# Self-attention gate on eight cores: a rebuilt opening (turning in f16, roots by block, two score tiles ahead of the flag, shifts by DMA, casts on GpSimd) and exponent sums added on VectorE

## The diff under test

The first two blocks are turned by f16 products of `xTh` and `xTl` with an identity, both parts on TensorE, and ScalarE copies both results out of PSUM; before, the f32 tokens were turned once, ScalarE cast the high part and VectorE subtracted the low one. Inverse roots are taken block by block for blocks 0 and 1, for blocks 2 and 3 on GpSimd, and for the rest after the flag. The first group starts with the block that was prepared first, and its two score tiles are issued ahead of the flag. The token sums of the last two blocks move from ahead of the flag to tiles 6 and 7. The transposing DMAs no longer wait for the flag. The skipped branch is written with loops on TensorE. TensorE turns the shifts of one block and DMAs those of the three others. Casts of blocks 4 to 7 to `xTh` go from ScalarE to GpSimd. Near the end VectorE adds the two copies of `zsum`, so that TensorE turns one, and the last two tiles' exponents, instead of the last one's, are summed straight from their f16 parts.

```diff
-    def turn(b):
-        for k in range(CH):
-            add("turn", b, None, k)
-
-    prepared = block_order(NB)
-    turn(prepared[0])
-    turn(prepared[1])
+    columns = [b for i in range(QB) for b in (i, QB + i)]
     for g in range((NT - QT) // GROUP):
-        for q, blk in enumerate(b for i in range(QB) for b in (i, QB + i)):
+        for blk in columns if g else block_order(NB):
...
+    BY_ACT = 3
...
+    Z_LATE = 2
     z_copy, z_prior, newest = {}, {}, {}
     for tile in by_v:
-        if tile.v == by_v[-1].v:
+        if tile.v >= len(by_v) - Z_LATE:
...

+        CHUNKS = [0, 1, 2, 4, 6, 8]
...
                 return 0
-            i = tile.o // GROUP + 4
-            return i if i < NB else 0
+            i = tile.o // GROUP + BY_ACT
+            return i if BY_ACT < i < NB else 0
...
-            wait_apart(sp, (shifts_final, 1))
             for i in range(2, NB):
                 n = prepared[i] * TPB
-                wait_apart(sp, (xTh_done, i + 1))
+                wait_apart(sp, cast(i))
                 sp.dma_start_transpose(xh[:, n:n + TPB].rearrange("p t k j -> p (t k) j"),
                                        xTh[:, n:n + TPB, :].rearrange("p t c -> p (t c)")).then_inc(xh_across[i - 2], 16)
+                if i - 1 < QB:
+                    wait_apart(sp, (wide_done, i))
+                    sp.dma_start_transpose(shift[:, cols(i - 1)].rearrange("p (t j) -> p t j", t=TPB),
+                                           s_wide[:, i - 1].rearrange("p t j -> p (t j)")).then_inc(shift_across[i - 2], 16)
                 wait_apart(sp, (xTl_done, i + 1))
                 sp.dma_start_transpose(xl[:, n:n + TPB].rearrange("p t k j -> p (t k) j"),
                                        xTl[:, n:n + TPB, :].rearrange("p t c -> p (t c)")).then_inc(xl_across[i - 2], 16)
@@ -431,11 +450,31 @@
             def power(n):

                 pool.wait_ge(ve_done, n + 1)
-                s = slice(2 * n * TPB, 2 * (n + 1) * TPB)
+                s = chunk(n)
...

+            def roots(n):
+
+                s, one = chunk(n), slice(CHUNKS[n] * TPB, (CHUNKS[n] + 1) * TPB)
+                pool.wait_ge(pow_done, n + 1)
+                nc.gpsimd.tensor_tensor(r1[:, s], r0[:, s], r0[:, s], ALU.mult).then_inc(pchain, 1)
+                nc.gpsimd.tensor_scalar(negm[:], mv[:, one, 0], -1.0, None, ALU.mult).then_inc(pchain, 1)
+                pool.wait_ge(pchain, 1)
+                nc.gpsimd.tensor_tensor(r2[:, s], r1[:, s], ve[:, s], ALU.mult).then_inc(pchain, 1)
+                pool.wait_ge(pchain, 3)
+                nc.gpsimd.tensor_scalar(r3[:, s], r2[:, s], -0.5 * 2 ** XS, 1.5 * 2 ** XS, ALU.mult, ALU.add).then_inc(pchain, 1)
+                pool.wait_ge(pchain, 4)
+                nc.gpsimd.tensor_tensor(rs[:, s], r3[:, s], r0[:, s], ALU.mult).then_inc(pchain, 1)
+                pool.wait_ge(pchain, 5)
+                nc.gpsimd.tensor_tensor(offset[:, one], negm[:], rs[:, one], ALU.mult).then_inc(rs_pool, 1)
+
+            def high_transposed(i):
+                wait_apart(pool, normalised(i))
+                n = prepared[i] * TPB
+                nc.gpsimd.tensor_copy(xTh[:, n:n + TPB, :], xTn[:, i % TURN_SLOTS]).then_inc(xTh_pool, 1)
+
             def low_transposed(i):
-                wait_apart(pool, (xTh_done, i + 1))
+                wait_apart(pool, cast(i))
                 n = prepared[i] * TPB
                 nc.gpsimd.tensor_tensor(xTl[:, n:n + TPB, :], xTn[:, i % TURN_SLOTS], xTh[:, n:n + TPB, :], ALU.subtract
...
             power(2)
+            roots(2)
+            low_transposed(1)
             power(3)
-            low_transposed(1)
             low_transposed(2)
+            power(4)
             low_transposed(3)
-            for tile in tiles[TURNED:]:
+            for tile in tiles:
                 if tile.v in z_copy:
                     add_sums(tile)
                 if prepares(tile):
+                    if prepares(tile) >= ACT_CASTS:
+                        high_transposed(prepares(tile))
                     low_transposed(prepares(tile))
...
-                act.wait_ge(rs_done, 1)
...
             def high_transposed(i):
                 act.wait_ge(*normalised(i))
                 n = prepared[i] * TPB
-                nc.scalar.copy(xTh[:, n:n + TPB, :], xTn[:, i % TURN_SLOTS]).then_inc(xTh_done, 1)
-
-            def high(tile):
-                act.wait_ge(s_ready, tile.k + 1)
-                nc.scalar.copy(channels(xh, tile.t, tile.row * TPB, TPB), wide(ps[:, tile.bank, :])).then_inc(xh_done, 1)
-
-            def shifts(i):
-                act.wait_ge(turned_ps, i + 1)
-                nc.scalar.copy(shift[:, cols(i)], ps[:, ACC + i, :]).then_inc(shift_done, 1)
-
-            for i in range(2):
-                normalise(i)
-            for tile in tiles[:TURNED]:
-                if tile.t == 0:
-                    high_transposed(place[tile.row])
-                high(tile)
+                nc.scalar.copy(xTh[:, n:n + TPB, :], xTn[:, i % TURN_SLOTS]).then_inc(xTh_act, 1)
+
+            def high(i):
+                act.wait_ge(turned_ps, 2 * i + 1)
+                for k in range(CH):
+                    nc.scalar.copy(channels(xh, k, prepared[i] * TPB, TPB), wide(ps[:, ACC + k, :])).then_inc(xh_done, 1)
+
+            def low(i):
+                act.wait_ge(turned_ps, 2 * i + 2)
+                for k in range(CH):
+                    nc.scalar.copy(channels(xl, k, prepared[i] * TPB, TPB), wide(ps[:, ACC + k, :])).then_inc(xl_done, 1)
+
+            def row_of_x():
+                act.wait_ge(xs_ps, 1)
+                nc.scalar.copy(x_row[:], ps[0:1, SUM_BANK, :].rearrange("p (t c) -> p t c", t=CH)).then_inc(xrow_done, 1)
+
+            normalise(0)
+            high_transposed(0)
+            high(0)
+            normalise(1)
+            high_transposed(1)
+            low(0)
+            high(1)
+            normalise(2)
             high_transposed(2)
-            high_transposed(3)
+            low(1)
             act.wait_ge(par_in, 16 * 5)
             nc.scalar.mul(nb2[:], b2c[:], -1.0).then_inc(par_done, 1)
-
-            act.wait_ge(xs_ps, 1)
-            nc.scalar.copy(x_row[:], ps[0:1, SUM_BANK, :].rearrange("p (t c) -> p t c", t=CH)).then_inc(xrow_done, 1)
-
             act.wait_ge(shifts_final, 1)
-            for i in range(QB):
-                shifts(i)

...
-            for tile in tiles[TURNED:]:
+            for tile in tiles:
+                if tile.k == 1:
+                    act.wait_ge(wide_ps, 1)
+                    nc.scalar.copy(shift[:, cols(0)], ps[:, ACC, :]).then_inc(shift_done, 1)
...
-                    if prepares(tile):
+                    if tile.o == 1:
+                        high_transposed(BY_ACT)
+                    if BY_ACT < prepares(tile) < ACT_CASTS:
                         high_transposed(prepares(tile))
+                    if tile.o == PER_GROUP // 2 - 1:
+                        row_of_x()
...
-                dve.wait_ge(ag_done, 2 * (n + 1))
-                s = slice(2 * n * TPB, 2 * (n + 1) * TPB)
+                dve.wait_ge(ag_done, CHUNKS[n + 1])
+                s = chunk(n)
...
-            def low_channels(tile):
-                dve.wait_ge(xh_done, place[tile.row] * CH + tile.t + 1)
-                nc.vector.tensor_tensor(channels(xl, tile.t, tile.row * TPB, TPB), wide(ps[:, tile.bank, :]),
-                                        channels(xh, tile.t, tile.row * TPB, TPB), ALU.subtract).then_inc(xl_done, 1)
...
-            for i in range(2):
+            def scales(n):
+                inverse_roots(n, chained)
+                s = chunk(n)
+                nc.vector.scalar_tensor_tensor(offset[:, s], mv[:, s, 0], -1.0, rs[:, s], ALU.mult, ALU.mult
+                                               ).then_inc(rs_done, 1)
+
+            for i in range(NB):
                 statistics(i)
-            for i in range(2):
-                variances(i)
-            guarded(0)
-            for i in range(2, NB):
-                statistics(i)
+                if i < 2:
+                    variances(i)
+                    guarded(i)
+                    if i == 0:
+                        scales(0)
+                    continue
                 if i == 2:
-                    inverse_roots(0, 2)
-                    s = slice(0, 2 * TPB)
-                    nc.vector.scalar_tensor_tensor(offset[:, s], mv[:, s, 0], -1.0, rs[:, s], ALU.mult, ALU.mult
-                                                   ).then_inc(rs_done, 1)
-                else:
+                    scales(1)
+                    continue
+                if i % 2:
                     variances(i - 1)
-                    if i % 2 == 0:
-                        guarded(i // 2 - 1)
-            variances(NB - 1)
-            guarded(NB // 2 - 1)
-
+                    variances(i)
+                    guarded((i + 1) // 2)
+
+            dve.wait_ge(ag_done, NB)
```

(224 more changed lines are left out.)

27 lines of the change are left out of this document (13 added, 14 removed).

## The computation

```python
mu = jnp.mean(x, axis=1, keepdims=True)
var = jnp.var(x, axis=1, keepdims=True)
x_norm = (x - mu) * jax.lax.rsqrt(var + EPS)
x_flat = x_norm.reshape(B, C, H * W)
correlation = jnp.einsum('bcn,bcm->bnm', x_flat, x_flat)
attn = jax.nn.softmax(correlation, axis=-1)
context = jnp.einsum('bcm,bnm->bcn', x_flat, attn).reshape(B, C, H, W)
s = jnp.mean(context + x, axis=(2, 3))
h = jax.nn.relu(s @ w1.T + b1)
cw = jax.nn.sigmoid(h @ w2.T + b2)
out = x + gamma * (context * cw[:, :, None, None])
```

## The kernel as it stood

| | us |
|---|---|
| median of 3 runs | 438.36 (438.28 to 438.44) |
| profiled execution, its own time | 440.52 |
| span of its slowest core, which the profile shows | 438.7 |
| spans of the eight cores | 434.3 to 438.7 |
| busy in the span: TensorE / VectorE / ScalarE / GpSimd | 408.4 / 360.9 / 288.0 / 139.5 |
| chain that ended last, by engine | TensorE 66%, VectorE 15%, issue 7%, ScalarE 5%, DMA 4% |

### One profiled run, no edit

How to read it: one execution, slowest core, us unless ns; L and a number is a source line. 1 busy time by engine, 2 the same in 40 slices (tenths; PEclk the granted TensorE clock), 3 DMA queues, 4 the chain that set the end, 5 groups by cost and what they waited for, 6 DMA issues and landing times.

```text
span 438.7 us, 7061 instructions; the slowest of 8 cores (434.3 to 438.7 us)
## 1 busy us (share of the span) xinstructions
PE 408.4 (93%) x2246; PEld 207.8 (47%) x2246; DVE 360.9 (82%) x624; ACT 288.0 (66%) x621; POOL 139.5 (32%) x151
## 2 busy tenths in 40 slices
PE   6749879999999999999999999999999999999981
PEld 0214334444445445455554545455455465676651
DVE  4985973878988989999999999999787997537866
ACT  1727785776877786877867767766767876434500
POOL 4565651122222222312223222443153354423200
PEclk9978998999999999999999999999999999999985
DMA  8416993434342544435354453776878698855505
GB/s 241 155 27 112 163 153 53 73 69 77 63 83 51 93 73 72 78 69 93 59 91 73 70 98 54 130 129 115 236 143 145 109 158 139 138 87 88 91 2 191
DMA packets 34727, 45.45 MB, mean 104 GB/s; under 512 B 15808, under 2 KB 15872, under 8 KB 34688
## 3 DMA queue, kind: packets, MB, share of 16 engines
q0 software_dynamic: 18288, 33.30, 44.8%
q1 hardware_dynamic: 16400, 11.67, 10.4%
HBM read 6.42 MB, written 2.10 MB: 19 GB/s over the span
## 4 chain that ended last, share of the span: by engine, by line
PE 66%; DVE 15%; issue 7%; ACT 5%; DMA 4%; POOL 1%; DVEq 0%; ACTq 0%; SPq 0%; POOLq 0%
PE ps L951 30%; PE ps L983 29%; DVE cacc L753 4%; DMA xl<-xTl 2%; PE ps L965 2%; ACT e_ring L564 2%; DVE weight L773 2%; DVE stats L610 2%; PE ps L957 2%; DVE t_ring L733 2%; DMA store<-xt 1%; PE ps L1004 1%; ACT eh_ring L560 1%; POOL xTl L440 1%; DVE store L884 1%
## 5 line engine op out<-in xcount | busy, mean ns | idle before, releaser
L448 POOL DMA_DIRECT2D zsum<-e_ring x127 | 110.5, 915 | 255.2 <-ACT e_ring L564 219.4
L733 DVE SCALAR_TENSOR_TENSOR t_ring<-ps,shift 128x512 f32<-128x512 f32 x128 | 87.7, 687 | 48.3 <-PE ps L951 32.5
L951 PE MATMUL ps<-xh 128*128 128x512 f16 (+3 forms) x288 | 106.4, 370 | 12.0 <-issue 5.5
L540 ACT ACTIVATE store<-ps,nbias 128x512 f32<-128x512 f32 x128 | 86.7, 679 | 34.0 <-DVE weight L773 29.0
L951 PE MATMUL ps<-xl,xh 128*128 128x512 f16 (+3 forms) x288 | 106.2, 369 | 0.0
L951 PE MATMUL ps<-xh,xl 128*128 128x512 f16 (+3 forms) x288 | 106.2, 369 | 0.0
L560 ACT ACTIVATE eh_ring<-t_ring 128x512 f16<-128x512 f32 x128 | 80.6, 630 | 36.8 <-DVE t_ring L733 24.8
L741 DVE TENSOR_TENSOR el_ring<-e_ring,eh_ring 128x512 f16<-128x512 f32 x128 | 90.0, 704 | 12.5 <-ACT e_ring L564 11.8
L983 PE MATMUL ps<-el_ring,xTh 128*128 128x512 f16 x256 | 97.5, 381 | 0.0
L983 PE MATMUL ps<-eh_ring,xTl 128*128 128x512 f16 x256 | 97.5, 381 | 0.0
L983 PE MATMUL ps<-eh_ring,xTh 128*128 128x512 f16 x256 | 97.5, 381 | 0.0
(11 more groups left out here) (106 smaller groups left out, 281.6 us busy)
## 6 DMA issues: line engine op xcount, KB each, us to landing
zsum<-e_ring POOLq DMA_DIRECT2D x127, 256.0 KB, 3.3
store<-xt SPq DMA_DIRECT2D x8, 512.0 KB, 8.9
store<-xq SPq DMA_DIRECT2D x4, 512.0 KB, 10.2
out<-store SPq DMA_DIRECT2D x8, 256.0 KB, 2.3
xh<-xTh SPq DMA_TRANSPOSE x6, 3.7
xl<-xTl SPq DMA_TRANSPOSE x6, 3.8
w1T<-w1t SPq DMA_DIRECT2D x1, 64.0 KB, 11.2
w2T<-w2t SPq DMA_DIRECT2D x1, 64.0 KB, 10.8
```

Of the source, the lines that this page charges most:

```text
L448: nc.gpsimd.dma_start(zsum[:, z_copy[v], cols(tile.blk)], e_ring[:, v % E_SLOTS, :], accum_op=ALU.add).then_inc(z_added[v % E_SLOTS], 16)
L540: nc.scalar.activation(store[:, tile.o % EXP_SLOTS, :], ps[:, tile.bank, :], ACT.Exp, bias=nbias[:, n:n + 1], scale=float(2.0 ** (-2 * XS) ...
L733: nc.vector.scalar_tensor_tensor(t_ring[:, tile.v % EXPONENTS, :], ps[:, tile.bank, :], float(2.0 ** (-2 * XS)), shift[:, cols(tile.blk)], ...
L951: last = nc.tensor.matmul(wide(ps[:, slot, new:]), a[:, tile.row, k, :], channels(c, k, tile.blk * TPB + len(kept), TPB - len(kept)), star ...
```

## A guess before measuring

TensorE was taken as the limit from about 66 us, so only opening and closing could gain: 438.4 - 4.8 (opening) - 2.9 (closing) = 430.7, called 431 us, expected between 425 and 437 us.

## Timing with the edit

Run time went up by 0.73%.

| | before | after |
|---|---|---|
| median, us | 438.40 | 442.05 (441.59 to 442.60, 4 runs) |
| ratio, with its 95% interval | 1 | 1.0073 (1.0050 to 1.0096) |
| profiled execution, its own time, us | 440.52 | 442.31 |
| spans of the eight cores, us | 434.3 to 438.7 | 436.4 to 440.4 |
| median span of the two dies, us | 435.2 and 435.2 | 439.3 and 438.9 |

The kernel became slower. Some executions fall into a state in which the cores of one die are slower; the ratios and their intervals leave these out, the medians count all executions. The last two rows say where the time went: the opening takes 5.1 us more up to tile 17, the closing gives back 1.7 us, and the middle is what it was.

The account below looks back on a forecast made before the run.

Parts of the forecast that it names:

- Casts on GpSimd, called even: Opening: casts on GpSimd lengthen the chain ending the fill, but it starts earlier, without flag or ScalarE's queue; counted as even.
- the strongest way to be slower: End of fill: four casts cost GpSimd 2.14 us each in its serial chain, +8.6 us, giving 442.5 us; slower 0.07.
- Two tiles ahead of the flag, -5.0 us: Opening: the first 12 products, 5.02 us at half speed, run before the flag while TensorE otherwise waits; -5.0 us.
- The shorter branch, 1.5 us: Opening: of the 4.22 us TensorE stands at the branch after the flag, the shorter branch saves 1.5 us.
- Half of the token sums behind the flag fall into waits, +1.7 us: Opening: two blocks' token sums behind the flag cost 3.5 us, about half hidden in waits for blocks; +1.7 us.
- The closing, 2.9 us: Closing: turning one sum copy halves four TensorE holds of 1.97 us, less eight small products; about -2.9 us.
- The additions on VectorE have slack: Closing: VectorE's additions of the two sum copies were said to have slack; no cost was given.

## Afterwards

### Why the prediction was wrong

**The outcome and its main cause.** 442.05 us was measured, 3.65 us more than before; 431 was forecast, with a range of 425 to 437. The main cause is the move of four casts (blocks 4 to 7, f32 to f16) from ScalarE to GpSimd. Put alone into the kernel before, it gave 442.61 us, a ratio of 1.0073 (1.0035 to 1.0111); taken alone out of the kernel after, it gave 438.27 us, 3.8 us less, level with before. That is most of the about 5 us that the opening lost; the closing gave 1.65 us back. Two things make the price:

- GpSimd now casts and subtracts for each block, and VectorE's operations stand beside both, also beside the subtraction that was there before. Summed over the first 35 us after the flag on core 0, VectorE's held operations took 8.5 us more than their free durations in the kernel after and 5.2 us with the casts back on ScalarE; 5.5 us in the kernel before and 8.2 us with the casts alone moved. These sums are durations of the roots, subtractions and normalisations in the trace, less 0.17, 0.68 and 1.38 us (four normalisations) each.
- The blocks come later: the last low part's transposing DMA is issued at 62.6 us (median of the cores), before at 58.0, and at 60.1 us with the casts alone moved. TensorE's last long wait for a low part grows to about 3 us in one piece, and behind it the granted clock is 0.83 from 60 to 70 us on seven of eight cores, which loses 1.7 us of full speed. With the casts on ScalarE it is 1.00 on all eight. With the casts alone moved into the kernel before, the clock fell on the slowest core alone, behind a wait of 4.4 us.

That the casts cost the time is shown by these two runs. How the price divides between the two is read from the traces; no run separates them. One run comes near: with the casts left on GpSimd and the inverse roots of the same blocks moved there from VectorE, the clock stayed at 1.00 from 60 to 70 us on all eight cores (on one it fell from 50 to 60 us instead) and the kernel took 440.31 us, 1.7 us less than after.

**Casts on GpSimd, called even.** The prediction said that casts there lengthen the chain that prepares the blocks, but that this chain also starts earlier, and put the two at nothing. This is the step that failed. The chain does start earlier (first transposing DMA at 23.4 to 26.4 us, before at 28.6 to 30.6) and yet ends 4.6 us later. It was priced by GpSimd's own durations. A cast takes 1.04 to 1.36 us there, ScalarE's took 1.05; the price lies in VectorE, whose 0.68 us subtraction took 1.87 beside a cast, and whose four normalisations took 4.24 us beside a cast and a subtraction where they took 3.19 beside the subtraction alone and 1.38 free. The sentence on the strongest way to be slower (442.5 us) named the right part and came near the time, but gave another reason, 2.14 us for each cast in GpSimd's serial chain; no cast took that long. That it came near is luck.

**Two tiles ahead of the flag, -5.0 us.** They did run there, 12 products, on five cores at full clock (on the slowest from 21.96 to 24.7 us) and on three partly at half, but nothing of it was left at tile 17. With the late blocks above, TensorE waited 5.6 to 6.4 us for low parts instead of 2.1 to 4.4, and on the slowest core the next tile after the branch ran at half speed in their place (six products in 2.57 us, where full clock takes 1.29). Work taken out of a stage that ends on the arrival of its data did not shorten it.

**The flag was not earlier.** It was written at 27.2 us, before at 26.4 (medians), and on the two slowest cores, 440.4 us each, only at 29.5. Three small VectorE operations ahead of it, a root and two on the variances, met work of GpSimd and took 1.99, 2.15 and 0.82 us; free they take 0.17 (before, one on the variances took 0.79). VectorE now stands still for only 1.2 us between its first statistics and the flag, so a core whose first block lands 3 us late (statistics from 7.1 us in place of 4.2) writes its flag 3 us late. In the kernel before VectorE waited 0.7 to 3.5 us there, and a core that began at 7.15 us still wrote its flag at 26.9.

**The shorter branch, 1.5 us.** It gave nothing: TensorE waits 4.1 us for the shifts that VectorE widens behind its own branch, where before it stood 4.2 us at its own. VectorE needs 3.6 us from the flag to its next work, and the two normalisations that it did beside its branch before are no longer there. Yet putting one of them back there, with casts and roots moved off too, took 439.01 us against 439.27 without it, so this did not set the end either.

**Half of the token sums behind the flag fall into waits, +1.7 us.** Without these sums the kernel took 442.12 us, so leaving them out gained nothing; but TensorE's waits then grew to 7.0 to 9.8 us and its clock fell further. What the sums cost while the blocks come late cannot be told from this.

**The closing, 2.9 us.** The mechanism was right, the size was not: the closing alone gave 1.65 us (437.12 us, ratio 0.9958, 0.9934 to 0.9983). A turn of the sums on TensorE shrank from 1.97 to 0.97 us as counted, but TensorE's products wait 1.1 us in all for VectorE's additions; "The additions on VectorE have slack" did not hold, and these waits are nearly all that is missing.

**What stays open.** With the casts on ScalarE the opening is still about 1 us later at tile 17 than before (75.3 against 74.3), although two tiles are done ahead. Moving the roots, one normalisation, or SyncE's order of transpositions (438.80 us) did not change that. The late flags are a part of it in the profiled execution: its three cores with a flag after 28.6 us take 436.1 to 436.4 us, the five others 433.6 to 434.4. This is read from the trace, no run tried it. It may also be that the last block is prepared one pair of tiles later in the order than before, and that the token sums then matter; neither was tried.

### What to carry to other kernels

Before work is moved to GpSimd, look at what VectorE runs at that time: here the price was not GpSimd's duration but the time that VectorE's two-input, copying and scaling operations on SBUF stood beside it, on the chain that feeds TensorE. Taking one held operation away gains little while GpSimd's stays, since the next one is held in its place. Work that is pulled ahead of a stage pays only if the arrival of that stage's data moves too, so price the last wait of the stage first. An engine that is filled to its last microsecond passes every late input on: look at the latest core, not at the median.

### What the hardware showed that was not expected

- A held VectorE operation waited for the rest of GpSimd's, however small it was: 2.08 us for a root of 128x8 elements that takes 0.17 us free, ending within 0.02 us of GpSimd's subtraction. VectorE's operations that read PSUM (`t_ring`, 0.69 us) and its statistics kept their durations beside GpSimd.
- On seven of eight cores a wait of 2.8 to 3.2 us between 58 and 65 us was followed by a stretch at half clock, 0.83 over the ten microseconds from 60 to 70 us. The eighth core waited 3.5 us there and kept full clock, and one core of the kernel before fell to 0.83 behind a wait of 2.1 us, so the length of the wait alone does not tell; what does was not tried.
- Where a branch is not taken, 3.6 us passed between the flag and VectorE's next work. Before, TensorE's first product came 4.2 us after the flag; after, with its branch body written as loops, it waited 4.1 us for VectorE, so what the loops save there cannot be seen.
